# One-hot rows of an edge batch: one operation with two tensor sources, or four with one

**Profile.** The page is one execution under the profiler, slowest core; times in us unless marked ns, Lnnn a source line. Parts: engine busy times, 40 slices in busy tenths (PEclk is TensorE's granted clock), DMA queues, the critical chain, the costliest instruction groups (busy, mean ns, idle before and its releaser), DMA issues. The chain is left out here.

```text
span 3196.3 us, 69265 instructions
## 1 busy us (share of the span) xinstructions
PE 1940.5 (61%) x12257; PEld 1224.2 (38%) x12258; DVE 1393.3 (44%) x4107; ACT 957.4 (30%) x2393; POOL 2186.3 (68%) x2013
## 2 busy tenths in 40 slices
PE   0055577777778766676676666565656445556727
PEld 0023255554545444454444344332323213234525
DVE  6755555555555554554444343333334213122231
ACT  4512144434333333333233232121212102123314
POOL 2475556777777777777777777777777777777612
PEclk9976699999898888898888787776777667678969
DMA  7554434444444444444444444444444433444422
GB/s 235 184 146 123 122 94 110 117 115 116 118 118 112 111 116 116 112 115 122 114 117 111 116 114 112 113 115 110 115 110 114 106 108 112 122 110 112 83 55 38
DMA packets 275750, 368.59 MB, mean 115 GB/s; under 512 B 99226, under 2 KB 215834, under 8 KB 275102
## 3 DMA queue, kind: packets, MB, share of 16 engines
q0 software_dynamic: 115824, 261.68, 32.6%
q10 hardware_dynamic: 71134, 66.90, 7.3%
q1 hardware_dynamic: 88144, 33.36, 4.0%
HBM read 273.96 MB, written 87.82 MB: 113 GB/s over the span
## 5 line engine op out<-in xcount | busy, mean ns | idle before, releaser
L627 POOL DMA_INDIRECT ring<-normed_rows,idx_now x1568 | 1566.7, 999 | 527.8 <-issue 432.5
L794 PE MATMUL psum<-ring,onehot 128*128 x1968 | 630.5, 459 | 697.9 <-PEq L790 685.1
L794 PEld LDWEIGHTS psum<-ring,onehot 128*128 x1968 | 211.3, 108 | 1039.1 <-issue 941.5
L643 POOL DMA_INDIRECT out<-ys,node x215 | 357.6, 1663 | 210.0 <-POOLq L642 118.2
L921 PE MATMUL psum<-xhi,w1hi 128*128 128x128 f16 x1720 | 388.0, 235 | 56.8 <-PEq L915 47.2
L1369 DVE TENSOR_TENSOR onehot<-iota_k,dst_f 128x512 f32 x492 | 340.8, 694 | 147.3 <-DVEq L1366 141.4
L921 PE MATMUL psum<-xhi,w1lo 128*128 128x128 f16 x1720 | 373.6, 227 | 0.6
L921 PE MATMUL psum<-xlo,w1hi 128*128 128x128 f16 x1720 | 373.6, 227 | 0.0
L938 PE MATMUL psum<-w2hi,hid_hi 128*128 x860 | 271.8, 316 | 113.3 <-PEq L934 111.5
L633 POOL DMA_INDIRECT routed_rows<-rows,pos x200 | 208.6, 1043 | 180.1 <-POOLq L649 118.5
L1151 ACT ACTIVATE g<-psum,fb1s 128x128 f32<-128x128 f32 x860 | 245.8, 368 | 278.1 <-ACTq L1149 276.3
(11 more groups left out here) (202 smaller groups left out, 2530.3 us busy)
## 6 DMA issues: line engine op xcount, KB each, us to landing
tile_in<-routed_rows ACTq DMA_DIRECT2D x215, 136.0 KB, 2.3
ring<-normed_rows,idx_now POOLq DMA_INDIRECT x1568
xin<-in_x SPq DMA_DIRECT2D x10, 1280.0 KB, 8.6
normed_rows<-pair SPq DMA_DIRECT2D x10, 1280.0 KB
xw<-in_x ACTq DMA_DIRECT2D x25, 512.0 KB
out<-y ACTq DMA_DIRECT2D x25, 512.0 KB
ys<-in_ffn_W ACTq DMA_DIRECT2D x16, 512.0 KB, 4.1
idx_now<-in_src_cols SPq DMA_DIRECT2D x398, 2.0 KB
```

The source lines that it names most:

```text
L627: pool.indirect_dma_start(ring[:, (g * U + j) * 2 * D:(g * U + j + 1) * 2 * D], None, table, bass.IndirectOffsetOnAxis(ap=idx_now[:, g, j: ...
L643: pool.indirect_dma_start(out, bass.IndirectOffsetOnAxis(ap=node[:, q:q + 1], axis=0), ys[:, q, :], None, compute_op=ALU.add).then_inc(add ...
L794: ins = pe.matmul(agg(bank), onehot[:, bass.ds(at + j * P, P)], ring[:, bass.ds(row + j * 2 * D, 2 * D)], start=start and j == 0, stop=False)
```

**Old kernel.**

| | before |
|---|---|
| median time | 3190.59 us |
| the profiled execution's own time | 3198.09 us |
| its span | 3196.3 us |
| granted TensorE clock, mean | 0.819 |
| GpSimd (POOL) busy | 2186.3 us, 68%, 2013 instructions |
| TensorE (PE) busy | 1940.5 us, 61% |
| VectorE (DVE) busy | 1393.3 us, 44%, 4107 instructions |
| ScalarE (ACT) busy | 957.4 us, 30% |
| GpSimd from 2400 to 3000 us | busy 456.14 us of 600, 436 instructions |
| GpSimd from 0 to 300 us | busy 157.41 us of 300 |
| first and last start of a gather | 154.6 and 3012.4 us |

**Computes.**

```python
# x: (12500, 256) f32; src, dst: (200000,) int32, sorted by dst
h = _layernorm(x)
agg = jax.ops.segment_sum(h[src], dst, num_segments=12500)   # the change acts here
z = (1.0 + eps) * h + agg
z = relu(z @ W1 + b1) @ W2 + b2
x = x + relu(layernorm(z + h) * gamma + beta)
# then: layernorm, router, the two best of 8 experts for each node,
# gelu(xn @ W1[e] + b1[e]) @ W2[e] + b2[e], weighted and added to x
```

**Patch.** The base of the window is no longer added to the 128 column numbers beforehand into a tile of 128 by 128 f32; only the base, one number for each partition, is copied. The four matrices of a batch are no longer made by one operation of 512 elements with two tensors in SBUF, but by four of 128 elements. Each reads one tensor, the column numbers in f16, and takes the base and the edge's node as two f32 scalars of the partition: (column + base) == node. The result is f16 as before.

```diff
-        iota_k = sb("iota_k", [P, 2, P])
+        base_k = sb("base_k", [P, 2])
...
-                dve.tensor_tensor(onehot[:, bass.ds(to, U * P)].rearrange("p (t e) -> p t e", t=U),
-                                  iota_k[:, half, :].unsqueeze(1).broadcast_to([P, U, P]),
-                                  dst_f[:, bass.ds(at, U)].unsqueeze(2).broadcast_to([P, U, P]),
-                                  ALU.is_equal).then_inc(onehot_ready, 1)
+                for j in range(U):
+                    ins = dve.tensor_scalar(onehot[:, bass.ds(to + j * P, P)], iota16[:], base_k[:, half:half + 1],
+                                            dst_f[:, bass.ds(at + j, 1)], ALU.add, ALU.is_equal)
+                ins.then_inc(onehot_ready, 1)
...
-                dve.tensor_scalar(iota_k[:, half, :], iota16[:], base[:, bass.ds(k, 1)], None, ALU.add).then_inc(chain, 1)
+                dve.tensor_copy(base_k[:, half:half + 1], base[:, bass.ds(k, 1)]).then_inc(chain, 1)
```

**Estimate beforehand.** The prediction took GpSimd to bound the kernel where the change acts. It summed -40 us of gather stretch removed, +10 us given back and +3 us of VectorE time to -27 us, so 3164 us, range 3135 to 3197.

**After the run.** Run time stayed within half a per cent, up by 0.37%.

The changed kernel takes 3200.59 us (median of 20 runs, 3191.54 to 3215.46), the kernel before 3189.16 us (20 runs, 3180.45 to 3196.9). The ratio is 1.0037, 95% interval 1.0025 to 1.0048: 11.4 us slower. Forecast was 27 us faster. Both profiled executions are slower than the medians, the one before by 8.9 us and the one after by 6.5 us.

The account below looks back on a forecast made before the run.

Parts of the forecast that it names:

- GpSimd bounds the kernel: Where the change acts, GpSimd's 1568 gathers of 999 ns set the time; VectorE, busy 44%, is not the limit.
- Long VectorE operations with two SBUF tensors stretch the indirect DMAs; removing them gives 40 us, and the short ones take 10 back: Gathers wait for the 492 one-hot operations of 0.69 us; removing these gains about 40 us, the short ones cost about 10.
- The 10 us to be given back: A gather caught in one of the new short operations waits 0.1 us at most, which gives back about 10 us.
- VectorE's batch rises from 0.69 to about 1.0 us, 150 us in all: VectorE's time for a batch rises from 0.69 to perhaps 1.0 us, 150 us in all, mostly in its idle time.
- Of that, 3 us reach the end: Added VectorE time costs 3 us, in the early steps, where GpSimd waits for VectorE's positions.
- The forecast for the other side: Four close operations block GpSimd 1.0 us a batch and delay positions and results: about 3215 us; slower by over 0.2%, chance 0.16.

**Why the prediction was wrong.**

**GpSimd bounds the kernel.** Only in part. From 1018 to 2939 us, where it runs 1360 of its 1983 indirect DMAs, all its waits beyond the usual gap of 0.30 us sum to only about 60 us. Before that and in the last step it waits for VectorE's positions, for expert tiles and, in the last step, for the indices of its gathers. The 44% for VectorE hides this: it is an average, and four waits for positions of 11 to 24 us between 240 and 475 us were in the trace before.

**Long VectorE operations with two SBUF tensors stretch the indirect DMAs; removing them gives 40 us, and the short ones take 10 back.** Right in mechanism and nearly in size: 30 us net was said, and GpSimd's busy time fell by 34.5 us, gathers from 999 to 980 ns. In the kernel before, the 168 gathers that started while a one-hot operation ran carried 36 us of stretch, close to the 40 us. The 10 us to be given back were wrong: the 286 gathers that started while one of the short operations ran took 0.95 us, as if undisturbed. The prediction leaned on a gather beside a long f32 to f16 operation with one source, and the new operations do not act like that one. With an idle operation of 0.69 us put ahead of 331 batches, the kernel was 22 us slower when that operation read two SBUF tensors than when it read one. The Trainium skill, in "SBUF — State Buffer", section "Who interferes with whom", says that a VectorE instruction with two SBUF inputs contends with a GpSimd instruction that reads SBUF. By that rule, these runs agree: gathers that started beside such an operation of 0.69 us took 1.18 us on average, and 0.95 us beside one of the same length with one input. The same section infers that an operation with two tensors does not hold up the making of a DMA's descriptors, since it takes only the shared read port; here it held up GpSimd's indirect DMAs, and the measurement decides. The section also says that a one-source operation in a 2-port mode blocks GpSimd wholly; here no run tells which mode any operation ran in. Four gathers in the two traces that started while a one-source conversion of 1024 f32 elements to f16 ran took 1.09 to 1.35 us, and the short f16 operations stretched none by much.

**VectorE's batch rises from 0.69 to about 1.0 us, 150 us in all.** Right: 142 us more busy time, 0.98 us a batch. Batches one behind the other went further, from 0.70 us apart to 1.23. The gap of 0.25 us behind each four was not in the sum; a likely cause, not tried alone, is that the queue's own work no longer hides behind one long operation. The Trainium skill, in "VectorE: DVE Perf Modes", section "The TRN2 errata — SBUF-src ops pay a fixed extra latency per instruction", says that many small tiles pay this latency each and advises 512 elements or more. The trace points the same way, with 0.31 us for 128 elements against 0.69 us for 512, though the two operations differ in kind and type as well. In one kind, f32 with two tensors in SBUF, the trace before has 0.68 us for 512 elements and 1.22 us for 1024, so by an estimate from these two about 0.15 us of each does not depend on the length.

**Of that, 3 us reach the end.** This is the step that failed, and it decided the sign. The main cause of the slower kernel is the added VectorE time in the early steps and the last one, where GpSimd waits for what VectorE makes. The batches lie ahead of the positions in VectorE's queue: GpSimd's waits for positions before 900 us grew from 81.2 to 102.8 us. The last step and tail, for which the prediction had no term, lost some 11 us more: the wait for positions there grew by 4 us, and the waits for gather indices, which are sent for as TensorE uses up batches, grew from 2.0 to 11.4 us. In place of 3 us the cost was over 40: GpSimd's idle time grew by 43.5 us. Shown by itself: the unchanged batches with an idle memset and its wait ahead of each, about as much VectorE time as the change adds, took 41.5 us more, with GpSimd's busy time within 4 us; and the change made only in the first nine steps, the last one and the tail took 3223.87 us, 36.0 us more, while the change made only in steps 9 to 23 took 3163.76 us, 24.1 us less. The two sum to +11.9 us where the whole change measured +11.4. It stays open why the kernel with the memset made up 17 us of its delay in the middle, and the one with the change at the ends alone made up none.

**The forecast for the other side.** It named a GpSimd that never gets between the four operations, together with delayed positions, 3215 us. The first half did not happen: GpSimd's busy time fell, and 286 gathers started while one of the four operations ran. The second half was the outcome.

**What to carry to other kernels.**

An engine that is busy 44% can still be late. Before its time is called free, look in each stage at who waits for its results, and charge the added time of a repeated operation there, here about 0.5 us a batch. An operation that reads two SBUF tensors cost GpSimd's indirect DMAs time here, but cutting it into short ones paid only where the engine that runs them had time to spare: here the same edit was worth -24 us in the middle and +36 us at the ends.

**What the runs showed of the hardware that was not expected.**

A gather that started while VectorE ran an operation with two SBUF tensors took up to 1.5 us in place of 0.95, and what it took beyond 0.95 us was the time left of that operation less 0.12 us. That is the mean over 371 gathers in four traces with 0.25 to 0.66 us left, and it is what the prediction read from one. Gathers that started within the first 0.04 us of such an operation were not stretched (38 of 39), and the trace does not say why. Gathers that were under way when a one-hot operation began took 0.96 us (66 in the kernel before), and so did those that started during an operation with two tensors of which one lay in PSUM (69).

VectorE took 0.30 to 0.31 us for a comparison of 128 f16 elements with two scalars of the partition, nearly as much as the f16 to f32 addition with one scalar (0.29 us at the median), and 0.69 us for 512 f32 elements with two tensors. A register operation for an address took 93 ns of its queue, three a batch. Why the four operations start some 0.22 us apart ((0.98 - 0.31) / 3), by the register operation, by the scalars or by the engine itself, was not tried and stays open.
